# Differential attention's opening: order of the first loads, the first normalisation and the rounding of the weights

**Trace summary.** One profiled execution on the slowest core, in us unless ns is written; L12 is line 12 of the kernel. 1 busy time (PEld: TensorE's weight loads), 2 busy tenths in 40 slices (PEclk: granted clock), 3 DMA queues, 4 the chain that ended last, 5 costly groups with the idle time before them and its releaser, 6 DMA issues. The chain is left out here.

```text
span 3203.2 us, 54060 instructions
## 1 busy us (share of the span) xinstructions
PE 3016.5 (94%) x19362; PEld 2112.7 (66%) x19362; DVE 2136.6 (67%) x4977; ACT 1625.7 (51%) x2781; POOL 734.2 (23%) x852
## 2 busy tenths in 40 slices
PE   4899999999999988999999977999999999999999
PEld 3566666666666654444444436888999999888887
DVE  3777777777777775788888835444666666555543
ACT  2455555555555554466666643333666666433332
POOL 2222222222222221344444321630000000111100
PEclk8999999999999997899999988999999999999999
DMA  4444445544455334577777626973666666766532
GB/s 107 92 91 95 95 99 106 109 91 96 98 106 109 68 79 121 152 212 217 222 205 221 177 96 236 328 260 122 245 246 239 238 240 237 281 224 222 194 128 78
DMA packets 283686, 527.16 MB, mean 165 GB/s; under 512 B 35086, under 2 KB 158734, under 8 KB 278302
## 3 DMA queue, kind: packets, MB, share of 16 engines
q1 hardware_dynamic: 259246, 377.01, 42.6%
q0 software_dynamic: 24176, 146.69, 13.0%
HBM read 294.82 MB, written 130.55 MB: 133 GB/s over the span
## 5 line engine op out<-in xcount | busy, mean ns | idle before, releaser
L548 ACT ACTIVATE d_probs<-d_e 128x512 f32<-128x512 f32 x768 | 417.3, 596 | 418.8 <-PE d_e L828 277.1
L2099 DVE TENSOR_TENSOR f_w_lo<-f_raw,f_w_hi 128x1536 fp32r<-128x1536 f32 (+1 forms) x205 | 350.1, 1708 | 269.4 <-ACT f_w_hi L2045 269.3
L676 DVE CUSTOM_DVE_ANT_0 d_m<-d_m,d_mask_w 128x256 f32<-128x256 f32 x1024 | 403.0, 456 | 71.7 <-PE d_m L851 70.4
L1288 ACT ACTIVATE c_probs<-d_e 128x512 f32<-128x512 f32 x512 | 281.4, 607 | 206.3 <-PE d_e L1477 205.9
L1377 DVE TENSOR_REDUCE c_mx<-d_m 128x1 f32<-128x512 f32 x512 | 320.5, 674 | 79.6 <-PE d_m L1467 79.3
L2292 PE MATMUL f_bank<-f_xh,f_w_hi 128*128 128x512 f32 (+2 forms) x1640 | 342.0, 331 | 22.5 <-DVE f_w_lo L2099 20.9
L2045 ACT CAST f_w_hi<-f_raw 128x1536 fp32r<-128x1536 f32 (+1 forms) x205 | 295.4, 1441 | 123.6 <-PE f_bank L2310 112.6
L2292 PE MATMUL f_bank<-f_xl,f_w_hi 128*128 128x512 f32 (+2 forms) x1640 | 338.7, 329 | 0.0
L2292 PE MATMUL f_bank<-f_xh,f_w_lo 128*128 128x512 f32 (+2 forms) x1640 | 338.7, 329 | 0.0
L2292 PEld LDWEIGHTS f_bank<-f_xh,f_w_hi 128*128 128x128 f32 (+1 forms) x1640 | 263.6, 184 | 56.8 <-issue 22.9
L2292 PEld LDWEIGHTS f_bank<-f_xh,f_w_lo 128*128 128x128 f32 (+1 forms) x1640 | 259.0, 185 | 27.8
(11 more groups left out here) (198 smaller groups left out, 5136.4 us busy)
## 6 DMA issues: line engine op xcount, KB each, us to landing
f_raw<-weights_in SPq DMA_DIRECT2D x88, 768.0 KB, 5.2
d_q_st<-d_q_tr SPq DMA_DIRECT2D x128, 256.0 KB, 5.4
x_sorted_scratch<-d_mask_w SPq DMA_DIRECT2D x78, 256.0 KB, 4.5
f_rows_in<-x_sorted_scratch SPq DMA_DIRECT2D x78, 256.0 KB, 3.0
y_sorted_scratch<-f_acc SPq DMA_DIRECT2D x78, 256.0 KB, 2.5
d_x_sb<-x_in SPq DMA_DIRECT2D x64, 256.0 KB, 4.4
d_q_st<-d_q_tr SPq DMA_DIRECT2D x128, 128.0 KB, 5.0
c_k_st<-c_kh SPq DMA_DIRECT2D x128, 128.0 KB, 3.1
```

The costliest lines, as they stand in the source:

```text
L548: a.activation(probs[:, g % PSLOTS, gi, :], e_ps[e % 2][:], ACT.Exp, scale=HD ** -0.5).then_inc(e_free[e % 2], 1)
L676: ins = v.tensor_tensor_reduce(half, half, mask_w[:], 1.0, LOWEST, ALU.add, ALU.max, mx[:, h % 2, br, first + a, t:t + 1])
L1288: a.activation(probs[g % PSLOTS][:, j, :], e_ps[e % 2][:], ACT.Exp, scale=XROWS ** -0.5).then_inc(e_free[e % 2], 1)
L2099: v.tensor_tensor(w_of(w_lo, u), raw_of(u), w_of(w_hi, u).bitcast(F32), ALU.subtract).then_inc(w_lo_done, 1)
```

**Starting point.**

- median of 3 runs: 3205.55 us (3205.02 to 3212.35)
- the profiled execution's own time: 3204.99 us
- its span in the profile: 3203.2 us
- mean granted TensorE clock: 0.975
- TensorE busy: 3016.5 us (94%)
- VectorE busy: 2136.6 us (67%)
- ScalarE busy: 1625.7 us (51%)

**Task.**

```python
def attn(h, wq, wk, wv, wo, ...):           # h = layernorm(x), (16, 256, 512)
    qp, kp, v = h @ wq.T, h @ wk.T, h @ wv.T  # q: 2 x 32 heads of 16, k: 2 x 8, v: 8
    q1, q2 = split(qp); k1, k2 = split(kp)    # rotary embedding on all four
    a1 = softmax(q1 @ k1.T / 4 + causal)
    a2 = softmax(q2 @ k2.T / 4 + causal)
    lam = exp(sum(lq1 * lk1)) - exp(sum(lq2 * lk2)) + LAMBDA_INIT
    return ((a1 - lam * a2) @ v * (1 - LAMBDA_INIT)) @ wo.T
x = x + attn(layernorm(x), ...)
```

**Change tried.** The two loads of sequence 0's rows become the first transfers, ahead of the identity, pieces 0 to 2 and the small constants; pieces 3 and 4 come last. Each weight piece has a semaphore of its own, and ScalarE rounds it when it has landed. `consts` counts only the nine small transfers (144). VectorE makes the statistics and the normalisation of sequence 0 before it waits for `consts`; it makes the remainders of pieces 0 to 2 in its preparation, and those of pieces 3 and 4 in the steps (-3, 4) and (-3, 5). ScalarE's preparation still rounds all five pieces before the exponential of the lambdas. TensorE waits for three remainders before the first projection, and for all five before the first output projection; the first exponentials, which overwrite `probs`, wait for all five too.

```diff
@@ -206,7 +206,7 @@
     e_ps = [ps(f"e{i}") for i in range(2)]
     o_ps = ps("o")
 
-    consts = sem("consts")
+    consts, w_loaded = sem("consts"), [sem(f"w_loaded{k}") for k in range(5)]
     w_hi_done, w_lo_done = sem("w_hi_done"), sem("w_lo_done")
     fills, fills_v = sem("fills"), sem("fills_v")
     lam_step = sem("lam_step")
@@ -321,10 +321,19 @@
         return PLACE["item", n, i, banks(i) - 1] if n >= 0 else None
 
     def sync(sp):
-        for hi, _, of, lo, end, to in raw:
+        def load(n):
+            for t in range(NT):
+                sp.dma_start(x_sb[:, t, :], rows(x, n * NT + t)).then_inc(x_loaded[t], 16)
+
+        def load_raw(k):
+            hi, _, of, lo, end, to = raw[k]
             n = hi.shape[2]
-            sp.dma_start(to, of[:, lo * n:end * n]).then_inc(consts, 16)
+            sp.dma_start(to, of[:, lo * n:end * n]).then_inc(w_loaded[k], 16)
+
+        load(0)
         sp.dma_start(idf[:], ident).then_inc(consts, 16)
+        for k in range(3):
+            load_raw(k)
         sp.dma_start(rope_sb[:].rearrange("p t a d -> p (t a d)"), rope).then_inc(consts, 16)
         sp.dma_start(flat(lam_in[:]), lambdas).then_inc(consts, 16)
         sp.dma_start(raw_mask[0], causal).then_inc(consts, 16)
@@ -332,12 +341,10 @@
         for lo in (0, 64):
             sp.dma_start(raw_mask[1][lo:lo + 64, :], causal[64 - lo:P - lo, :]).then_inc(consts, 16)
             sp.dma_start(raw_mask[2][:, lo:lo + 64], causal[:, 64 - lo:P - lo]).then_inc(consts, 16)
+        for k in (3, 4):
+            load_raw(k)
         sp.nop().then_inc(nm_placed, 1)
         sp.nop().then_inc(x1_stored, 1)
-
-        def load(n):
-            for t in range(NT):
-                sp.dma_start(x_sb[:, t, :], rows(x, n * NT + t)).then_inc(x_loaded[t], 16)
 
         def place_max(h):
 
@@ -384,7 +391,6 @@
             sp.wait_ge(m_free[slot], u + 2)
             sp.dma_start(rows(x1, b * NT + t), x1_sb[:, t, :]).then_inc(x1_stored, 16)
 
-        load(0)
         sp.wait_ge(fills_v, 1)
         for par in range(2):
             for br in range(2):
@@ -482,8 +488,8 @@
 
     def scalar(act):
         a = nc.scalar
-        act.wait_ge(consts, 224)
-        for hi, _, _, lo, end, of in raw:
+        for k, (hi, _, _, lo, end, of) in enumerate(raw):
+            act.wait_ge(w_loaded[k], 16)
             a.copy(flat(hi[:, lo:end, :]), of).then_inc(w_hi_done, 1)
         act.wait_ge(lam_step, 2)
         a.activation(lam_e[:], lam_s[:], ACT.Exp).then_inc(lam_step, 1)
@@ -491,7 +497,7 @@
         for i in range(2):
             act.nop().then_inc(e_free[i], 1)
 
-        act.wait_ge(w_lo_done, 5)
+        act.wait_ge(w_lo_done, 3)
         act.wait_ge(fills, 4)
         act.wait_ge(fills_v, 4)
 
@@ -542,6 +548,8 @@
         def exponentials(g, gs):
 
             act.wait_ge(p_free[g % PSLOTS], g // PSLOTS + 1)
+            if g == 0:
+                act.wait_ge(w_lo_done, 5)
             for gi in gs:
                 e = 4 * g + gi
                 act.wait_ge(e_full[e % 2], e // 2 + 1)
@@ -581,8 +589,26 @@
 
     def vector(dve):
         v = nc.vector
+        def statistics(n):
+            for t in range(NT):
+                dve.wait_ge(x_loaded[t], n * 16 + 16)
+                v.bn_stats(stats[:, t, :], x_sb[:, t, :]).then_inc(stats_ready, 1)
+            dve.wait_ge(stats_ready, n * NT + NT)
+            dve.sem_inc(passed, 1)
+            for t in range(NT):
+                v.bn_aggr(mv[:, t, :], stats[:, t, :]).then_inc(mv_ready, 1)
+
+        def normalise(n):
+            dve.wait_ge(rstd_ready, n + 1)
+            dve.wait_ge(mv_ready, n * NT + NT)
+            for t in range(NT):
+                v.tensor_scalar(x_sb[:, t, :], x_sb[:, t, :], mv[:, t, 0:1], rstd[:, t:t + 1],
+                                ALU.subtract, ALU.mult).then_inc(xn_ready, 1)
+
         v.memset(flat(rot_c[:]), 1.0).then_inc(fills_v, 1)
-        dve.wait_ge(consts, 224)
+        statistics(0)
+        normalise(0)
+        dve.wait_ge(consts, 144)
 
         v.tensor_tensor(lam_pr[:], lam_in[:, 0:4:2, :], lam_in[:, 1:4:2, :], ALU.mult).then_inc(lam_step, 1)
         dve.wait_ge(lam_step, 1)
@@ -592,9 +618,13 @@
         dve.wait_ge(t_full[0], 1)
         v.memset(mask_w[:, 0:P], 0.0)
         v.tensor_copy(flat(mask_t[:]), t_ps[0][:, 0:2 * P]).then_inc(fills_v, 1)
-        for k, (hi, low, _, lo, end, of) in enumerate(raw):
+        def weights_lo(k):
+            hi, low, _, lo, end, of = raw[k]
             dve.wait_ge(w_hi_done, k + 1)
             v.tensor_tensor(flat(low[:, lo:end, :]), of, flat(hi[:, lo:end, :]).bitcast(F32), ALU.subtract).then_inc(w_lo_done, 1)
+
+        for k in range(3):
+            weights_lo(k)
         dve.wait_ge(lam_step, 3)
         v.tensor_tensor(lam_d[:], lam_e[:, 1:2], lam_e[:, 0:1], ALU.subtract).then_inc(lam_step, 1)
         dve.wait_ge(lam_step, 4)
@@ -609,22 +639,6 @@
             dve.nop().then_inc(t_free[i], 2)
         for i in range(MSLOTS):
             dve.nop().then_inc(m_free[i], 1)
-
-        def statistics(n):
-            for t in range(NT):
-                dve.wait_ge(x_loaded[t], n * 16 + 16)
-                v.bn_stats(stats[:, t, :], x_sb[:, t, :]).then_inc(stats_ready, 1)
-            dve.wait_ge(stats_ready, n * NT + NT)
-            dve.sem_inc(passed, 1)
-            for t in range(NT):
-                v.bn_aggr(mv[:, t, :], stats[:, t, :]).then_inc(mv_ready, 1)
-
-        def normalise(n):
-            dve.wait_ge(rstd_ready, n + 1)
-            dve.wait_ge(mv_ready, n * NT + NT)
-            for t in range(NT):
-                v.tensor_scalar(x_sb[:, t, :], x_sb[:, t, :], mv[:, t, 0:1], rstd[:, t:t + 1],
-                                ALU.subtract, ALU.mult).then_inc(xn_ready, 1)
 
         def split(which, n, k, first):
 
@@ -732,9 +746,11 @@
             maxima(scores[:1])
             if turn_in(j, q) is not None:
                 divide(turn_in(j, q))
-            if q == 4 and rows_in(j + 1) is not None:
+            if j == -3 and q in (4, 5):
+                weights_lo(q - 1)
+            if q == 4 and rows_in(j + 1):
                 statistics(rows_in(j + 1))
-            if q == 5 and rows_in(j + 1) is not None:
+            if q == 5 and rows_in(j + 1):
                 normalise(rows_in(j + 1))
             if item_in(j, q):
                 rope_products(*item_in(j, q))
@@ -748,11 +764,10 @@
         mm = nc.tensor.matmul
         for s in range(PSLOTS):
             pe.nop().then_inc(p_free[s], 1)
-        pe.wait_ge(consts, 224)
+        pe.wait_ge(consts, 144)
         nc.tensor.transpose(t_ps[0][:, 0:P], raw_mask[0], idf[:])
         nc.tensor.transpose(t_ps[0][:, P:2 * P], raw_mask[2], idf[:]).then_inc(t_full[0], 1)
         pe.nop().then_inc(t_full[1], 1)
-        pe.wait_ge(w_lo_done, 5)
         pe.wait_ge(fills, 4)
         pe.wait_ge(fills_v, 4)
 
@@ -786,6 +801,8 @@
         def project_heads(n, i):
             what, t = ITEMS[i]
             lo, width = (2 * D, 384) if what == "k" else (what * 512, 512)
+            if n == i == 0:
+                pe.wait_ge(w_lo_done, 3)
             if i in (0, 2, 4):
                 evacuated("x", n)
             project(("proj", n, i), wq_hi, wq_lo, lo, width, t)
@@ -907,6 +924,7 @@
                 if g2 and q in (4, 5) and b is not None:
                     if q == 4:
                         evacuated("attn", b)
+                        pe.wait_ge(w_lo_done, 5)
                     project(("out", b, q - 4), wo_hi, wo_lo, 0, D, q - 4)
                 if g is not None:
                     key_banks(g, g2)
```

**Forecast.** The prediction took the serial opening before TensorE's row transposes as the bound, with TensorE 94% busy later. 8.5 us off VectorE's chain plus 0.5 us for the constants made 9.0 us, from 3205.5 to 3196.5 us, likely 3190 to 3203.

**Effect.** Run time stayed within half a per cent, down by 0.18%.

The changed kernel takes 3200.57 us (median of 22 runs, 3194.76 to 3210.75) against 3207.41 us for the kernel before (22 runs beside it, 3202.27 to 3214.38). The ratio is 0.9982, with a 95% interval of 0.9975 to 0.9989: 0.18% faster, 3.5 to 8.0 us. The profiled execution took 3201.6 us, with a mean granted clock of 0.973.

A forecast was written before the change was run, and what follows sets the result against it.

The forecast's parts named there:

- An earlier start shifts everything behind it: Opening: all work of the stage hangs on TensorE's row transposes, so starting them earlier than 30.52 us shifts everything behind.
- 4.8 us for the normalisation, 2.4 us for two remainders, 1.3 us for the first wait for a rounded piece: 8.5 us: VectorE's chain before the row transposes: these three pieces of work and waiting go from it, together 8.5 us.
- The constants land 0.5 us sooner, because there is 0.5 MB less ahead of them: Opening transfers: 0.5 MB less ahead brings up to about 1 us, counted as 0.5 because 1 MB behind shares the transfers.
- The moved remainders cost nothing, because VectorE is idle there: At j = -3: two remainders of 1.2 us each fit where VectorE idles up to 10.48 us waiting for TensorE.
- The clock may give or take a few microseconds, or at the worst 20 us more of low clock eat the gain: Slow spells at 50 to 110 us: a few microseconds, unsigned; at worst about 3207 us; slower by over 0.3% got 0.05.

The follow-up runs named there:

- the weights' half of the change: The changed kernel with sequence 0's rows loaded last and normalised in the steps of j = -4; 3201.67 us against 3212.64 for the kernel before, ratio 0.9970.

**Why the prediction was right in the whole, and wrong in two of its terms.**

The main cause of the measured outcome: the first normalisation, two of the five remainders of the weights and a wait for ScalarE no longer stand on VectorE between the landing of the small constants and the first work of TensorE. So TensorE's first row transposes start 8.1 us earlier, at 22.41 instead of 30.52 us; the moved remainders give back 1.1 us of it, and the remaining 7 us come out at the end. The measured gain is 6.8 us by the medians (3207.41 to 3200.57), 3.5 to 8.0 us by the ratio's interval. The forecast was a gain of 9.0 us and 3196.5 us, in a range of 3190 to 3203 us, with a gain under 0.3% as the likelier of the two outcomes. Of the 4.1 us between 3196.5 and 3200.57, 2.2 are the smaller gain; the other 1.9 are not of the change, for the kernel before itself took 3207.41 us in these runs and 3205.55 in the three that the forecast started from.

- **An earlier start shifts everything behind it.** Right. A delay of 21.6 us in the opening of the kernel before made it 21.7 us slower by the medians, and in seven kernels the time at equal clock (the granted clock's share taken out by a line through 122 runs) followed the start of the first scores within 1.4 us.
- **4.8 us for the normalisation, 2.4 us for two remainders, 1.3 us for the first wait for a rounded piece: 8.5 us.** The lengths were right: from the constants' landing to the transposes the kernel needs 7.8 us instead of 16.1, 8.3 us less. The halves show it too: with only the rows loaded and normalised first this stretch was 4.6 us shorter, with only the weights' half of the change 3.7 us.
- **The constants land 0.5 us sooner, because there is 0.5 MB less ahead of them.** This step failed. They landed 0.2 us later, 14.59 for 14.40 (in three kernels with the changed kernel's order of transfers it was 14.59 to 14.78, and 14.40 and 15.07 in two with the order of before, so there is no gain to be seen). Counting megabytes was the mistake, for two larger shifts cancel here. Loading the rows first delays the constants: from 14.40 to 18.46 us with nothing else changed, and from 12.51 to 14.59 us with the megabyte of output-projection weights behind them. Moving that megabyte behind them brings them forward: from 14.40 to 12.51 us with the rows last (there the identity moves ahead too), from 18.29 to 14.59 us with the rows first. At the 400 GB/s of the trace 0.5 MB takes 1.3 us, and 1 MB takes 2.6 us, so the bytes explain the size only roughly. Most of the shift is there already when SyncE issues the last small transfer: at 7.70 us before, 11.88 with the rows first and nothing else, 10.67 with the rows first and the megabyte ahead, 8.27 in the changed kernel and 6.62 with the weights' half alone; it lands 5.9 to 7.6 us after that. With the rows first the transfers came to hold the 400 GB/s late (at 8 us where nothing else was moved, at 5 us in the changed kernel, at 3 us before), and some of SyncE's issues took up to 1.46 us instead of about 0.45. The page "DMA: Bandwidth & Descriptors" of the Trainium skill says, in its section on queues, rings and completion order, that each DMA engine consumes the descriptors of a queue in ring order; the earlier landing with the megabyte behind agrees with that. Why the transfers run slowly behind the rows, and whether the long issues are the cause of that or follow from it, is open.
- **The moved remainders cost nothing, because VectorE is idle there.** This step failed too. VectorE was idle there (1.86 us in the first of the two gaps, 10.48 us in the second), but GpSimd was not: its rotary sums of 128x512 took 2.19 and 2.25 us instead of 1.29 and 1.27, and they are on the chain to the first score matmuls. The changed kernel's lead fell from 8.1 us at the row transposes to 6.9 at the first scores. With the remainders held until GpSimd had finished, the sums took 1.29 and 1.27 us, the q transposes behind them started 1.0 us sooner, and the lead at the first scores was the full 7.9 us of the start; with the remainders in the preparation, the q transposes started 1.3 us later. So what looked like 2.4 us was worth 1.3. The page "GPSIMD Engine Reference" of the Trainium skill, in section 1 (Specifications), has GpSimd share its interfaces to the on-chip memory SBUF with VectorE, with contention when VectorE's instruction has two inputs in that memory. The trace agrees: the remainders have two such inputs.
- **The clock may give or take a few microseconds, or at the worst 20 us more of low clock eat the gain.** True of single executions; as an effect of the change it wasn't seen. In the two profiled executions the lead shrank from 6.9 to 2.5 us between 90 and 125 us, where the granted clock was 0.85 after the change and 0.96 before. But over 22 runs of the changed kernel and 46 of the kernel before the mean clock is the same, 0.9746, and the kernel with only the rows moved, 0.7 us ahead of before at 90 us, lost 6.6 us in the same stretch of its profiled execution. So the size seen in the one trace isn't a regular cost of the change; what sets off a single slow spell stays open.

Opening against forecast: 9.0 us, less 0.5 and 0.2 for the constants, less 0.2 of small gaps, gives the 8.1; GpSimd takes 1.1, which leaves 7.0, where 6.9 was measured at the first scores.

**What to carry to other kernels.**

Here a serial opening was worth nearly its full length in a kernel that TensorE limits later. The place to measure such a gain is a marker behind the opening, not the end: runs of one kernel lie 16 us apart, the change is 7 us. Before work is moved into an engine's idle time, look at what the other engines do there, GpSimd above all. And where one wait counts many transfers, the order of issue decides: the large pieces that nobody needs yet belong behind the small ones that everybody waits for, and putting anything in front is paid for in that wait. The rows in front cost 2.1 to 4.1 us there, for a normalisation of 4.6 us: alone they brought 0.5 us, and on top of the weights' half 2.5 us.

**What the runs showed of the hardware that was not expected.**

- Two transfers of 256 KB in front of the queue delayed the last of nine small transfers by 2.1 us in one order of the rest and by 4.1 us in the other.
- GpSimd's addition of 128x512 float32 took 1.27 us alone and 2.2 us beside a VectorE subtraction of 128x1024 with two inputs in the same memory; one of the two subtractions took 1.67 us instead of 1.22. Beside VectorE's rotary products, which read one operand from the accumulation banks, GpSimd kept 1.26 us.
- The time of an execution goes with its mean granted clock: 1.84 us for 0.001, over 122 runs. Between 0.971 and 0.979 that makes most of the 16 us between the fastest and the slowest run of the changed kernel.
- In the opening the granted clock is shown as 1.00, but four matmuls of 128x384 took 1.48 us at 27.4 us and 0.85 us at 30.4 us. They start 0.32 us apart in the first group and 0.17 us in the second. In the kernel before, where the profile shows the lower level, four matmuls of 128x512 start 0.43 us apart (at 56.7 us), and 0.23 us behind it (at 60.5 us). By the same ratio the first matmuls ran at 1.2 GHz, although the profile shows no change of clock there:

```profile
27.37 1.48 PE L797 MATMUL d_m<-d_wq_lo,d_tr_hi 128*128 128x384 f32 x4
...
30.40 0.85 PE L797 MATMUL d_m<-d_wq_lo,d_tr_hi 128*128 128x384 f32 x4
```
